# Queries of the second attention repeated by DMA through a scratch, pixels of the embedding step by step, and constants of the first attention loaded beside it

**Profiler page.** The page is one execution under the profiler, slowest core; times in us unless marked ns, Lnnn a source line. Parts: engine busy times, 40 slices in busy tenths (PEclk is TensorE's granted clock), DMA queues, the critical chain, the costliest instruction groups (busy, mean ns, idle before and its releaser), DMA issues. The chain is left out here.

```text
span 2457.1 us, 60590 instructions
## 1 busy us (share of the span) xinstructions
PE 2054.5 (84%) x23048; PEld 1652.0 (67%) x23048; DVE 1269.1 (52%) x3165; ACT 764.5 (31%) x1997; POOL 912.7 (37%) x1325
## 2 busy tenths in 40 slices
PE   3699999999414999999959999999999834288993
PEld 3588888887313788888848888888888711135662
DVE  5367777777567222222236556666556563043444
ACT  0134444443100222222224444444444310013552
POOL 5133333332101677777522222222222115702444
PEclk8689999999655999999969999999999966688996
DMA  8200000000204866666401110111110141202335
GB/s 163 69 14 25 25 25 25 25 25 22 83 0 156 249 194 191 194 191 195 118 22 29 30 32 26 32 32 32 28 32 26 34 120 56 76 8 68 100 100 223
DMA packets 120191, 190.24 MB, mean 77 GB/s; under 512 B 19230, under 2 KB 103436, under 8 KB 113229
## 3 DMA queue, kind: packets, MB, share of 16 engines
q0 software_dynamic: 35136, 100.92, 15.0%
q1 hardware_dynamic: 83406, 86.92, 12.1%
q10 hardware_dynamic: 1536, 0.89, 0.1%
HBM read 137.48 MB, written 60.12 MB: 80 GB/s over the span
## 5 line engine op out<-in xcount | busy, mean ns | idle before, releaser
L944 ACT ACTIVATE a_ex<-a_p_s,a_ntop 128x164 f32<-128x164 f32 (+1 forms) x512 | 168.2, 395 | 374.2 <-DVE a_ntop L868 374.2
L868 DVE TENSOR_REDUCE a_ntop<-a_p_s 128x3 f32<-128x492 f32 x192 | 116.5, 607 | 261.4 <-PE a_p_s L1035 212.9
L1965 ACT ACTIVATE s_hid<-s_p_h,s_w 128x256 f32<-128x256 f32 x288 | 112.8, 474 | 299.6 <-PE s_p_h L1995 269.1
L347 DVE TENSOR_TENSOR a_outer<-a_p_e,a_v0x 128x984 f32<-128x984 f32 x128 | 151.4, 1183 | 97.7 <-ACT a_v0x L432 61.5
L2006 PE MATMUL s_p_y<-s_w,s_hid 128*128 128x192 f32 x1152 | 201.5, 328 | 0.0
L2006 PEld LDWEIGHTS s_p_y<-s_w,s_hid 128*128 128x128 f32 x1152 | 185.4, 190 | 8.3 <-issue 8.0
L1025 PE MATMUL a_p_s<-a_qk,a_qh_a 128*32 128x164 f32 x2688 | 181.0, 308 | 0.0
L1025 PE MATMUL a_p_s<-a_qk,a_qh_b 128*32 128x164 f32 x1344 | 179.7, 306 | 0.0
L1922 DVE COPY s_xt<-s_p_x 128x512 f32<-128x512 f32 x48 | 33.2, 692 | 254.9 <-PE s_p_x L1976 129.1
L1901 POOL DMA_INDIRECT h<-s_y,s_at x96 | 152.4, 1587 | 22.5 <-issue 22.0
L2154 PE MATMUL sh_p_h<-f_xt,sh_w 96*96 96x512 f32 (+1 forms) x176 | 89.8, 669 | 84.5 <-DVE sh_prod L2116 39.1
(11 more groups left out here) (340 smaller groups left out, 4587.2 us busy)
## 6 DMA issues: line engine op xcount, KB each, us to landing
slots<-in_a_pad SPq DMA_DIRECT2D x32, 272.8 KB, 3.1
s_x<-slots SPq DMA_DIRECT2D x45, 194.0 KB
a_hb<-h SPq DMA_DIRECT2D x128, 63.0 KB
a_hres<-h SPq DMA_DIRECT2D x128, 63.0 KB
s_back<-picked SPq DMA_DIRECT2D x12, 576.0 KB, 7.3
f_h<-h SPq DMA_DIRECT2D x8, 768.0 KB
rows<-f_rows SPq DMA_DIRECT2D x1, 4100.0 KB
h<-a_hnew SPq DMA_DIRECT2D x64, 63.0 KB
```

What stands on the lines that cost most here:

```text
L347: nc.vector.tensor_tensor(outer[r % 2][:], p_e[:, :, 0:2 * T].rearrange("p m (a t) -> p m a t", a=2), v0x[r % 2][:].unsqueeze(2).broadcast ...
L868: nc.vector.tensor_reduce(ntop[0:rows, QG * k:QG * k + n], p_s[0:rows, k % 2, 0:n * T].rearrange("p (i t) -> p i t", i=n), AX, ALU.max, ne ...
L944: a = nc.scalar.activation(ex[k % 3][0:rows, sl, :], p_s[0:rows, k % 2, sl * T:(sl + 1) * T], ACT.Exp, bias=ntop[0:rows, at:at + 1])
```

**Timings so far.**

| what | value |
|---|---|
| time, median of 3 (lowest to highest) | 2457.99 us (2454.44 to 2461.63) |
| the profiled execution: its time, its span | 2458.95 us, 2457.1 us |
| TensorE (PE) matmul busy | 2054.5 us, 84% |
| VectorE (DVE) busy | 1269.1 us, 52% |
| ScalarE (ACT) busy | 764.5 us, 31% |
| GpSimd (POOL) busy | 912.7 us, 37% |
| DMA, all queues | 190.24 MB, mean 77 GB/s |

**Task.**

```
# embedding: image patches and tokens, 36 + 128 = 164 rows of 192 for each of 32 sequences
y   = einsum('bchw,rc->bhwr', x, W_repr) + b_repr          # 3 channels -> 5
img = einsum('rbnp,rep->bne', patches(y), W_proj) + b_proj.sum(0)
txt = segment_table[seg] + positions + token_table[ids]
h   = concat([img, txt], axis=1)
h   = h + attention0(layernorm(h)); h = h + moe0(layernorm(h))
# second attention: 12 heads of 16, relative positions clipped at 32
q, k, v = heads(layernorm(h) @ Wq + bq), ...
scores  = einsum('bhqd,bhkd->bhqk', q, k) + einsum('bhqd,qkd->bhqk', q, rel_emb[clip(q_pos - k_pos)])
h = h + (softmax(scores * 0.25) @ v) @ Wo + bo
```

**Change tried.** The second attention no longer spreads the queries by TensorE. ScalarE's copy of the projections is split into queries and keys; the queries go from SBUF to a DRAM scratch (16 rows, one per element of a head), and one DMA reads the scratch back eight times over into `q_rep`, 128 partitions. VectorE's three masked products read `q_rep`. The parts move in the tables: the input transpose goes from group 0 to group 5 of the sequence before, the projection from group 1 to group 0, the statistics and normalise to groups 2 and 4, the three products to groups 4 and 5. In the embedding the pixels arrive in six parts, in the order of the steps, behind the position table; the bias row is computed once and added by a matmul of one row; each step has its own buffer for the image rows. The constants of the first attention are allocated around both stages, and loaded in the embedding.

```diff
 # embedding
+PIX_STEPS = 2
+PIX_PARTS = [(KI * NI * IT[i][0], KI * NI * sum(IT[min(i + PIX_STEPS, len(IT)) - 1])) for i in range(0, len(IT), PIX_STEPS)]
-            for k in range(KI):
-                sp.dma_start(pix[:, k, :], c["pix"][k]).then_inc(pix_in[k], 16)
             sp.dma_start(pos[:], c["pos"]).then_inc(pos_in, 16)
...
+            for k, (lo, hi) in enumerate(PIX_PARTS):
+                sp.dma_start(pix[:, lo:hi], c["pix"][:, lo:hi]).then_inc(pix_in[k], 16)
+            sp.wait_ge(pad_cleared, 1)
+            for dst, src in consts0:
+                sp.dma_start(dst, src).then_inc(next_in, 16)
...
-            for k in range(KI):
-                pe.wait_ge(pix_in[k], 16)
+            for k in range(2):
+                nc.tensor.matmul(p_b[:, 0:D], ones[:], mixed[:, CIN, k, :], start=(k == 0), stop=False)
+            nc.tensor.matmul(p_b[:, 0:D], ones[0:R, :], b_proj[:], start=False, stop=True).then_inc(bias_done, 1)
             for i, (b0, nb) in enumerate(IT):
+                if i % PIX_STEPS == 0:
+                    pe.wait_ge(pix_in[i // PIX_STEPS], 16)
...
-                for k in range(2):
-                    nc.tensor.matmul(out, ones[:, 0:nb * NI], mixed[:, CIN, k, :], start=False, stop=False)
-                nc.tensor.matmul(out, ones[0:R, 0:nb * NI], b_proj[:], start=False, stop=True
+                nc.tensor.matmul(out, ones[0:1, 0:nb * NI], bias[0:1, :], start=False, stop=True
                                  ).then_inc(image_done, 1)
...
-                if i >= 2:
-                    act.wait_ge(image_stored[i % 2], 16 * sum(n for _, n in IT[i % 2:i:2]))
 # first attention
-            sp.wait_ge(cleared, 1)
-            for dst, src in consts:
-                sp.dma_start(dst, src).then_inc(const_in, 16)
 # second attention
+        q_rep = sb("q_rep", [128, NH, TP])
+        q_rows = nc.dram_tensor("a1_q_rows", (HS, NH * TP), F32, kind="Internal").ap()
+            def repeat_queries(b, p):
+                sp.wait_ge(qk_copied, 6 * b + 2)
+                by_head = q_rows.rearrange("j (h t) -> h j t", h=NH)
+                sp.dma_start(by_head[0:8], qk[p][:, 0, :]).then_inc(q_stored, 16)
+                sp.dma_start(by_head[8:NH], qk[p][0:64, 1, :]).then_inc(q_stored, 16)
+                sp.wait_ge(q_stored, 32 * b + 32)
+                sp.dma_start(q_rep[:].rearrange("p h t -> p (h t)"),
+                             q_rows.unsqueeze(0).broadcast_to([8, HS, NH * TP])).then_inc(q_rep_in, 16)
-            staged(sp, main, {0: [(load, 2), (residual, -2), (store, -2), (clear, 0)]})
+            staged(sp, main, {0: [(load, 2), (residual, -2), (repeat_queries, 1), (store, -2), (clear, 0)]})
             def block_queries(i):
                 def part(b, p):
-                    dve.wait_ge(spread_done, 3 * b + i + 1)
                     if i == 0:
+                        dve.wait_ge(q_rep_in, 16 * b + 16)
                         wait_reuse(dve, scores_done, NGR * (b - 1))
...
-                                            p_heads[:, :, 0:TP].rearrange("p h (n q) -> p h n q", q=QB),
+                                            q_rep[:, 4 * i:4 * i + 4, :].rearrange("p h (n q) -> p h n q", q=QB),
...
             staged(dve, main, {
                 (0, 1): [(copy_turned(4), -1), (divide, -2)],
                 (1, 1): [(copy_turned(5), -1), (values, 0)],
-                (2, 1): [(copy_turned(0), 0)],
-                (3, 1): [(block_queries(0), 1), (copy_turned(1), 0), (residual, -2)],
-                (4, 1): [(block_queries(1), 1), (copy_turned(2), 0), (statistics, 2)],
-                (5, 0): [(block_queries(2), 1)],
-                (5, 1): [(copy_turned(3), 0), (normalise, 2), (turn_sums, -1)]})
+                (2, 1): [(copy_turned(0), 0), (statistics, 2)],
+                (3, 1): [(copy_turned(1), 0), (residual, -2)],
+                (4, 1): [(copy_turned(2), 0), (normalise, 2), (block_queries(0), 1)],
+                (5, 0): [(block_queries(1), 1)],
+                (5, 1): [(copy_turned(3), 0), (block_queries(2), 1), (turn_sums, -1)]})
...
-            staged(act, main, {0: [(copy_turned(4), -1), (copy_xt, 1)], 1: [(copy_turned(5), -1), (copy_qk, 1)],
+            staged(act, main, {0: [(copy_turned(4), -1), (copy_q, 1)], 1: [(copy_turned(5), -1), (copy_k, 1)],
                                2: [(copy_turned(0), 0)], 3: [(copy_turned(1), 0)], 4: [(copy_turned(2), 0)],
-                               5: [(copy_turned(3), 0)]})
+                               5: [(copy_turned(3), 0), (copy_xt, 2)]})
...
             staged(pe, main, {
-                (0, 1): [(turn(4), -1), (turn_in, 1), (project_values, 0)],
-                (1, 1): [(turn(5), -1), (project_in, 1)],
+                (0, 1): [(turn(4), -1), (project_in, 1), (project_values, 0)],
+                (1, 1): [(turn(5), -1)],
                 (2, 1): [(turn(0), 0), (project_out, -2)],
-                (3, 1): [(spread_queries(0), 1), (turn(1), 0), (context, -1)],
-                (4, 1): [(spread_queries(1), 1), (turn(2), 0)],
-                (5, 0): [(spread_queries(2), 1)],
-                (5, 1): [(turn(3), 0)]}, lead=4)
+                (3, 1): [(turn(1), 0), (context, -1)],
+                (4, 1): [(turn(2), 0)],
+                (5, 1): [(turn(3), 0), (turn_in, 2)]}, lead=6)
```

More of the change, by code:

```diff
@@ L97, in rows_of, with attention0_consts, sb, build_attention0 @@
     return h[bass.ds(b * T + T0[j], n), :]
+def attention0_consts(nc, ctx, c):
+    def sb(name, shape):
+        return ctx.enter_context(nc.sbuf_tensor("a0_" + name, shape, F32))
+    ident = sb("ident", [128, 128])
+    wqkv = sb("wqkv", [GF, G, 3 * D])
+    wproj = sb("wproj", [GF, G, D])
+    spread = sb("spread", [GF, HG, 3, 128])
+    wv_pad = sb("wv_pad", [128, 2, 3 * HS])
+    bv = sb("bv", [GF, 1])
+    reset = sb("reset", [GF, T])
+    head_mask = sb("head_mask", [GF, HG])
+    tail_rows = sb("tail_rows", [NG, GF])
+    set_mask = sb("set_mask", [TR, 2, NC])
+    consts = [(ident[:], c["ident"]), (wqkv[:], c["wqkv"]), (wproj[:], c["wproj"]),
+              (spread[:], c["spread"]), (bv[:], c["bv"]), (reset[:], c["reset"]),
+              (head_mask[:], c["head_mask"]), (tail_rows[:], c["tail_rows"]), (set_mask[:], c["set_mask"]),
+              (wv_pad[:, :, HS:2 * HS], c["wv"])]
+    return consts, {"ident": ident, "wqkv": wqkv, "wproj": wproj, "spread": spread, "wv_pad": wv_pad, "bv": bv, "reset": reset, "head_mask": head_mask, "tail_rows": tail_rows, "set_mask": set_mask}
 @stage
-def build_attention0(nc, h_in, h_out, c):
+def build_attention0(nc, h_in, h_out, c, k):
     with ExitStack() as ctx:
@@ L119, in build_attention0 @@
         NRD = len(ROUNDS)
[L120 to L129, removed]
+        ident, wqkv, wproj, spread, wv_pad, bv, reset, head_mask, tail_rows, set_mask = (k[n] for n in (
+            "ident", "wqkv", "wproj", "spread", "wv_pad", "bv", "reset", "head_mask", "tail_rows", "set_mask"))
         half = sb("half", [TR, 2])
@@ L180, in build_attention0 @@
         p_w = p_q[0:GF, 1, 0:G * T].rearrange("p (g t) -> p g t", g=G)
-        const_in = sem("const_in")
         cleared = sem("cleared")
@@ L223, in build_attention0 @@
         hnew_ready = sem("hnew_ready")
[L225 to L228, removed]
         block = ctx.enter_context(nc.Block())
@@ L259, in _ @@
         def _(pool):
-            nc.gpsimd.memset(wv_pad[:], 0.0).then_inc(cleared, 1)
             nc.gpsimd.memset(kdiag[:], 0.0).then_inc(cleared, 1)
@@ L267, in _ @@
             nc.gpsimd.memset(zero[:], 0.0).then_inc(cleared, 1)
-            pool.wait_ge(cleared, 8)
-            pool.wait_ge(const_in, 16 * len(consts))
+            pool.wait_ge(cleared, 7)
             def root(b, p):
@@ L316, in _ @@
         def _(dve):
-            dve.wait_ge(const_in, 16 * len(consts))
-            dve.wait_ge(cleared, 8)
+            dve.wait_ge(cleared, 7)
             def statistics(b, p):
@@ L405, in _ @@
         def _(act):
-            act.wait_ge(const_in, 16 * len(consts))
             def normalise(b, p):
@@ L463, in _ @@
         def _(pe):
-            pe.wait_ge(const_in, 16 * len(consts))
-            pe.wait_ge(cleared, 8)
+            pe.wait_ge(cleared, 7)
             def turn_in(b, p):
@@ L622, in attention1_consts @@
     bo = sb("bo", [TR, D])
-    spread = sb("spread", [128, 8, 128])
     query_mask = sb("query_mask", [128, TP])
@@ L629, in attention1_consts @@
               (bv[:], c["bv"].broadcast_to([TR, D])), (bo[:], c["bo"].broadcast_to([TR, D])),
-              (spread[:], c["spread"]), (query_mask[:], c["query_mask"]), (head_mask[:], c["head_mask"]),
+              (query_mask[:], c["query_mask"]), (head_mask[:], c["head_mask"]),
               (rel[:], c["rel"])]
-    return consts, {"ident": ident, "wqk": wqk, "wv": wv, "wo": wo, "bq": bq, "bk": bk, "far_k": far_k, "far_q": far_q, "bv": bv, "bo": bo, "spread": spread, "query_mask": query_mask, "head_mask": head_mask, "rel": rel}
```

(76 more changed lines are left out.)

**Predicted.** The second attention's loop was taken as bound by TensorE, then by VectorE after the change; 2458 - 25 (embedding, constants) - 16 (second attention) = 2417, stated as 2420 us, 8 times in 10 between 2388 and 2448.

**Effect.** New time over old: 1.0107, so slower.

The changed kernel is slower: 2481.34 us (median of 15 executions, 2466.26 to 2495.3) against 2453.94 us (15, 2441.28 to 2470.06) for the kernel before on the same chips; the ratio is 1.0107, 95% interval 1.0077 to 1.0137. The forecast was 2420 us, faster, in 2388 to 2448. The profiled execution took 2476.72 us, its span is 2474.9 us.

A forecast was written before the change was run, and what follows sets the result against it.

The forecast's parts named there:

- The embedding ends about 17 us earlier, the constants give 8 more, 25 us in all.: Embedding and start of first attention: position table and first pixels come first, constants are already there; 25 us gained.
- The bias: Embedding: each step was to lose three of its four bias matmul records.
- VectorE's chain of three products becomes the limit, 0.5 us less per sequence, 16 us in all.: Second attention's loop: spreading matmuls go, VectorE's chain ends about 0.6 us later; net 0.5 us per sequence, 16 us saved.
- The queries land in time.: Second attention's loop: the forecast sum counted no wait by VectorE for the repeated queries, 1,032 KB per sequence.
- side case: Second attention: repeated queries land late, the fetch taking 13 us; about 2540 us; chance of slower 0.07.
- If late, 4 us late in each sequence, 2540 us.: Second attention: the fetch comes about 4 us after VectorE wants it, 32 times, giving about 2540 us; slower 0.07.

**Why the prediction was wrong.**

The main cause of the slowdown is the wait for the repeated queries. The round trip through the DRAM scratch, 3.1 us for the store and 11.4 us for the fetch, closes a ring of 22.1 us from one sequence to the next, longer than the 21.7 us that a sequence took before. In every step, the first ones too, that makes about 22 of the 40 us that the second attention lost between its first and last input transposes. The rest lies in nine of 31 steps, in which TensorE's granted clock was 0.50 to 0.93 instead of 1.00 and which took 24.2 us on average; with the reordered fetch, and TensorE's waits for the products down to 0.70 us, the clock was 1.00 from 1300 to 1880 us, so the lower clock fits the waits, but it was not tried by itself. With only the dimensions of the fetch reordered (the scratch's 16 rows outermost, the eight repeats inside) it took 7.0 us instead of 11.3, and the kernel went from 1.1% slower than before to 0.9% faster (2435.14 us against 2462.34). With two buffers, and products that read the queries fetched for the sequence before, so that none waits for its own sequence's fetch, it was 1.2% faster (2436.65 us), the fetch still in its old order and all the traffic there.

Step by step:

- *The embedding ends about 17 us earlier, the constants give 8 more, 25 us in all.* Right as a mechanism and near in size. The last image copy came 15.1 us earlier and the next stage's first statistics 20.8 us; the second attention started 26.1 us earlier. The first attention itself took 5.3 us less between its first and last input transpose, but that length varied from 473 to 491 us in the five traces with the new embedding (485 before), so the last 5 us are not shown to belong to the change. With the new embedding and the old second attention, and 19 idle matmuls that keep TensorE's later program in its place, the kernel took 2427.28 us against 2463.75. The bias was misread: a step had six records of bias matmuls and lost four, not three of four.
- *VectorE's chain of three products becomes the limit, 0.5 us less per sequence, 16 us in all.* Right as a mechanism and near in size, but only where the queries are there in time. With the reordered fetch the loop ran at 21.25 us a sequence against 21.7 before, and TensorE waited 0.70 us for the third product. The stage as a whole took 11.5 us less in its trace; the times don't show this gain, for the kernel with the new embedding alone (ratio 0.9895) was as fast as this one (0.9906).
- *The queries land in time.* This is the step that failed. The sum put the wait for them at nothing without a reason, and left the late landing to a side case at 7 chances in 100. That side case had a fair price for the fetch: 13 us, scaled from 7.3 us for 576 KB (12.8 for the 1,008 KB of the page's count), measured 11.4. What it lacked was the ring: store, fetch, products, TensorE's matmul that reads the products, projection and query copy follow each other from one sequence to the next, 22.1 us.
- *If late, 4 us late in each sequence, 2540 us.* Too much. The lateness is not added to each sequence on top: the query copy waits for the projection, the projection stands behind the matmul of group 0 that reads the masked queries, and that one waits for the products, so the whole loop slows until it is as long as the ring. VectorE's wait was 8.8 us in the first sequence and 1.1 us in each later one, and the stage lost 40.2 us between its first and last transposes, about 44 with its end.

The sum as measured: 26 us gained ahead of the second attention, 44 us lost in it, 18 us slower in the profiled executions (2457.1 to 2474.9 us span); the medians differ by 27.

**What to carry to other kernels.**

A DMA round trip put into a software pipeline is to be priced as a ring: add up store, wait, fetch, the work that uses it, and the work that makes the next one ready; as long as each sequence waits for its own, the loop can't be shorter than that sum, however idle the engines are. Price the fetch by a single transfer of its kind, and try the broadcast dimension inside, with a larger one ahead of it: here that alone was worth 1.0107 against 0.9906 in the ratio to the kernel before. And when a run that only undoes something is slower than both kernels, look at the instruction queue before believing it.

**What the runs showed that was not expected.**

With the old second attention put back behind the new embedding the kernel took 2540.44 us, and the same second attention 761 us instead of 663. TensorE's program in the embedding had become 19 matmuls shorter, so the loop's body stood elsewhere. The instruction queue then moved 180 packets instead of 72; TensorE's loop makes 13 passes over two sequences each and so jumps back 12 times; the 108 extra packets are nine for each jump, as the trace shows them in a pass, of 16 KB each (2.95 MB in 180), and 12 steps took 29.0 to 31.5 us instead of 21.7, about 8 us lost in each. 19 idle matmuls behind the embedding put the packets back to 72, the stage to 663.4 us and the kernel to 2427.28 us. The Trainium skill, Runtime: NRT & Kernel Launch (Instruction fetch mechanics), says that TensorE holds 128 KiB of instructions, loaded in blocks of 16 KiB. Worked out from these figures, an estimate, eight blocks are held; the trace's nine packets in a pass agree with a loop body that in one place fits into the blocks held and in the other reaches into a ninth, and is then loaded again in every pass. That the blocks' borders are the reason was not tried by itself. The changed kernel, whose loop body is twelve matmuls a sequence shorter, showed 76 packets, only one of them between 1445 and 1930 us, in its loop, so this cost has no part in its slowdown.
